# An eight-core decoder kernel: five edits to the order of its side work, padding mask moved from PE to GpSimd

## The chip, the cores and the metric

One Trainium2 chip, eight cores. Each core runs the same program on one of eight batch entries and reads the same weights from HBM. The time is device microseconds of the slowest core. Engines are named as in the profile: PE (TensorE), DVE (VectorE), ACT (ScalarE), POOL (GpSimd), SP (SyncE, which here issues nearly all loads).

## The reference, cut to what matters

Two decoder layers on x (8 x 128 tokens x 512), all in float32, each sublayer applied to a layer norm of x and added to x:

```python
x = x + L0_attn(layernorm(x), int4-like codes and scales)      # 32 heads of 128, 8 kv heads, causal, rotary
x = x + L0_xattn(layernorm(x), ctx, mask, position_bias, ...)  # returns its input plus attention
x = x + L0_ffn(...)                                            # 8 rank-64 experts, top 2 of a softmax gate
x = x + L1_attn(...)                                           # 32 heads of 16, 8 kv heads, causal
x = x + L1_xattn(layernorm(x), ctx, ...)                       # 32 heads of 128, 8 kv heads, biases
x = x + L1_ffn(...)                                            # dense 512x512 + one of three rank-16 adapters
```

L0_xattn normalizes its input once more (an RMS norm with weights) for the queries. Its scores are q k^T + position_bias[head], and where the mask is set the score is replaced by a very large negative value; then softmax and values. It returns "hidden_states + out", so the normalized x itself is added to x as well. L1_ffn picks an adapter by comparing the batch number with a list of starts.

## The kernel before, in words

Work goes in blocks of weights, 512 x 512 (1 MB of float32 or int32), in one fixed order (`ORDER`). The stages, by the names of the code: SELFATT, CROSS0 (L0_xattn), "moe", NARROW (L1_attn), CROSS1, "ffn". SELFATT, CROSS0 and CROSS1 run in eight steps of four heads; `step_blocks(layer, s)` lists the blocks of a step: in CROSS0 q of step s, k of s+1, o of s-2, v of s+1. SP loads blocks, two halves each, into five raw slots (`weights_raw`), as they come free.

*Code blocks (SELFATT).* DVE turns a tile of codes into weights, (code - 8) * scale (L1166). The scale row must stand on all partitions: PE broadcasts row r of `scales` (`broadcast_row`, L606) into a bank, ahead of the tile. `scales` is made from `scales_raw` by ACT (`scales_high_part`, L1076) and DVE (`scales_low`, L1400). At the very start ACT issues the loads of x and of the scale table; x is centered, PE transposes it (`norm`, L634), broadcasts the first scale rows and starts the first product.

*Other blocks.* Each weight is split in two parts of less precision for three products on PE (`product`, L147 and L152): ACT writes the high part (`stream.high`, L244, 128x1024 at a time), the low part is raw minus high. Of the four tiles of a CROSS0 block POOL does one (`low_gpsimd`, L252, 128x512) and DVE three, as one 512 and one 1024 wide (`low_vector`, L260); of later blocks POOL does two. Every engine's instructions are in order; `low(task)` on POOL and DVE works on blocks up to five ahead of the one named, and the five split slots (`weights_split`) are freed when PE has used a block.

*A CROSS0 step.* PE first puts the padding mask into the score bank (identR times `pad_add`, L739) and adds q k^T (L757). DVE adds the position bias from `head_mask[s % 3]` (L1284) when its load has landed and takes the row maximum (L1287); ACT takes the exponentials (L976); in the next step DVE normalizes (`probs`, L1300), PE transposes (L611), ACT copies to `probsT` (L967), PE multiplies with the values (L771). `pad_add` is made by DVE in SELFATT step 4. SP loads a bias of step s >= 3 into its buffer after DVE has read the one of step s-3.

*Norms.* DVE has the statistics, POOL the powers (L1546, L1547). At the norm ahead of CROSS0 DVE also adds the normalized x to x (L1229). `choose_adapter` (L1380 to L1384) is four small DVE operations after CROSS0's step 3. In "moe" DVE goes through a chain of small operations (L1440 to L1458: the two best experts and their shares) and scales the experts' hidden values (L1460), which PE then transposes (L611). PE runs products of no use (`stay_busy`, L624) where it would else wait, six of them ahead of that transpose.

## Time and profile before

| | |
|---|---|
| time, median of 3 runs | 405.85 us (405.48 to 445.57) |
| the profiled execution's own time | 407.72 us |
| its span (slowest core, 7) | 406.2 us |
| spans of cores 0 to 6 | 403.7, 400.0, 401.6, 401.4, 403.2, 401.3, 400.3 us |
| busy: PE, DVE, ACT, POOL | 92%, 74%, 59%, 36% of the span |
| mean DMA rate of core 7 | 220 GB/s, 89.44 MB |
| granted PE clock, mean of core 7 | 0.995 |

The time is that of the slowest core's span and about 1.5 us around it. Busy shares are averages over stages with different limits. In core 7's trace SELFATT ends at about 132 us, CROSS0 at about 262, NARROW at about 319, and CROSS1 at about 395.

### The profile page before, as it was taken

The page shows a single profiled execution, that of the slowest core. Times are in us where ns is not written, and L with a number is a line of the kernel's source. Part 1 is how long each engine was busy: PE and PEld are TensorE (multiplying, and loading weights), DVE is VectorE, ACT ScalarE, POOL GpSimd, SP SyncE. Part 2 cuts the span into 40 slices and gives each one's busy share as a digit, 9 for nine tenths or more (in the row PEclk, how much of TensorE's full clock was granted, in tenths as well). Part 3 has the DMA queues.
Part 4 walks back from the last instruction along what each step waited for, and adds up shares of the span by engine and source line. Part 5 has one row for each costly group of instructions (what it writes and reads, how often), then busy time and mean ns, then how long its engine had stood idle before and what let it go on. Part 6 is the DMA issues. An engine that isn't in the chain of part 4 may idle for free.

```text
span 406.2 us, 6487 instructions; the slowest of 8 cores (400.0 to 406.2 us)
## 1 busy us (share of the span) xinstructions
PE 374.8 (92%) x1722; PEld 269.1 (66%) x1722; DVE 300.8 (74%) x432; ACT 239.0 (59%) x542; POOL 147.7 (36%) x111
## 2 busy tenths in 40 slices
PE   1898999999999699889999999998899898999996
PEld 0554555555565588768787888776668667777774
DVE  0688676766474997979999999775795558887743
ACT  3110534344666757878659779466573368888530
POOL 0012111001323423435245367653800286765401
PEclk9999999999999989999999999999999999999999
DMA  6998799778777999999999999973365048980000
GB/s 173 264 284 256 218 280 239 245 257 260 233 218 234 296 294 277 308 341 304 273 275 304 329 277 323 221 288 104 105 209 155 1 132 259 257 273 14 2 0 26
DMA packets 28178, 89.44 MB, mean 220 GB/s; under 512 B 4288, under 2 KB 5056, under 8 KB 28144
## 3 DMA queue, kind: packets, MB, share of 16 engines
q1 hardware_dynamic: 27856, 88.52, 72.5%
q10 hardware_dynamic: 288, 0.52, 0.4%
q8 instruction: 15, 0.25, 0.3%
q14 instruction: 19, 0.16, 0.1%
HBM read 88.76 MB, written 0.26 MB: 219 GB/s over the span
## 4 chain that ended last, share of the span: by engine, by line
PE 67%; DMA 11%; DVE 10%; issue 5%; ACT 5%; DVEq 0%; POOL 0%; ACTq 0%; POOLq 0%; SPq 0%
PE proj_bank L147 10%; PE y_bank L163 9%; PE y_bank L147 7%; PE proj_bank L163 6%; PE proj_bank L152 5%; PE score_bank L757 4%; DMA weights_raw<-weights_o 4%; PE y_bank L152 3%; PE outT_bank L779 3%; DVE weights_split L260 3%; PE turn_bank L611 3%; DMA weights_raw<-weights_v 3%; PE probsT_bank L611 3%; ACT weights_split L244 2%; DMA weights_raw<-weights_k 2%
## 5 line engine op out<-in xcount | busy, mean ns | idle before, releaser
L252 POOL TENSOR_TENSOR weights_split<-weights_raw,weights_split 128x512 fp32r<-128x512 f32 x82 | 125.3, 1542 | 104.6 <-ACT weights_split L244 104.2
L260 DVE TENSOR_TENSOR weights_split<-weights_raw,weights_split 128x512 fp32r<-128x512 f32 (+1 forms) x89 | 123.2, 1422 | 11.0 <-ACT weights_split L244 9.1
L244 ACT ACTIVATE weights_split<-weights_raw 128x1024 fp32r<-128x1024 f32 x114 | 116.2, 1053 | 19.5 <-PE y_bank L152 7.9
L147 PE MATMUL proj_bank<-weights_split,contextT 128*128 128x512 f32 x160 | 43.6, 414 | 3.8 <-DVE weights_split L260 2.6
L163 PE MATMUL y_bank<-weights_raw,v_step 128*128 128x512 f32 x88 | 44.5, 604 | 0.0
L147 PE MATMUL proj_bank<-weights_split,xT 128*128 128x512 f32 x144 | 37.5, 402 | 1.4 <-DVE v_all L1391 1.0
L147 PE MATMUL y_bank<-weights_split,outT 128*128 128x512 f32 x144 | 36.8, 397 | 1.1 <-ACT outT L1119 0.6
L147 PEld LDWEIGHTS proj_bank<-weights_split,contextT 128*128 128x128 f32 x160 | 29.7, 192 | 12.3 <-issue 6.3
L1536 POOL TENSOR_TENSOR q_tok<-direct,crossed 128x512 f32<-128x512 f32 x9 | 11.8, 1308 | 70.2 <-DVE crossed L1245 69.8
L976 ACT ACTIVATE probs<-score_bank,neg_max 128x128 f32<-128x128 f32 x74 | 26.2, 367 | 13.5 <-DVE neg_max L1287 13.4
L147 PEld LDWEIGHTS y_bank<-weights_split,outT 128*128 128x128 f32 x144 | 26.6, 188 | 8.4 <-issue 2.3
L163 PE MATMUL proj_bank<-weights_raw,v_step 128*128 128x512 f32 x64 | 31.8, 592 | 0.0
L147 PEld LDWEIGHTS proj_bank<-weights_split,xT 128*128 128x128 f32 x144 | 25.7, 188 | 7.0 <-issue 2.3
L1287 DVE TENSOR_REDUCE neg_max<-score_bank 128x4 f32<-128x512 f32 (+1 forms) x19 | 12.8, 675 | 23.3 <-PE score_bank L757 21.7
L967 ACT ACTIVATE probsT<-probsT_bank 128x512 f32<-128x512 f32 (+1 forms) x24 | 13.8, 575 | 23.3 <-PE probsT_bank L611 23.3
L1003 ACT ACTIVATE qT<-turn_bank 128x512 f32<-128x512 f32 x17 | 10.1, 594 | 23.7 <-PE turn_bank L611 23.7
L163 PEld LDWEIGHTS y_bank<-weights_raw,v_step 128*128 128x128 f32 x88 | 16.6, 195 | 10.6 <-issue 9.3
L606 PE MATMUL proj_bank<-scales,row_choice 128*128 128x512 f32 x28 | 19.0, 679 | 4.9 <-DVE scales L1400 3.9
L1166 DVE SCALAR_TENSOR_TENSOR weights_raw<-weights_raw,proj_bank 128x512 f32<-128x512 int32 x28 | 19.1, 684 | 5.5 <-PE probsT_bank L606 2.4
L152 PE MATMUL proj_bank<-weights_split,contextT 128*128 128x512 f32 x80 | 22.5, 403 | 0.0
L1166 DVE SCALAR_TENSOR_TENSOR weights_raw<-weights_raw,turn_bank 128x512 f32<-128x512 int32 x28 | 19.1, 683 | 2.4 <-PE turn_bank L606 2.1
L152 PE MATMUL y_bank<-weights_split,outT 128*128 128x512 f32 x72 | 20.8, 411 | 0.0
(228 smaller groups left out, 652.7 us busy)
## 6 DMA issues: line engine op xcount, KB each, us to landing
weights_raw<-weights_q SPq DMA_DIRECT2D x50, 512.0 KB, 7.5
weights_raw<-weights_o SPq DMA_DIRECT2D x50, 512.0 KB, 5.8
weights_raw<-weights_k SPq DMA_DIRECT2D x24, 512.0 KB, 6.9
weights_raw<-weights_v SPq DMA_DIRECT2D x24, 512.0 KB, 8.5
head_mask<-in_position_bias SPq DMA_DIRECT2D x8, 256.0 KB, 7.3
head_mask<-in_scales SPq DMA_DIRECT2D x4, 256.0 KB, 7.0
weights_raw<-weights_moe_a SPq DMA_DIRECT2D x2, 512.0 KB, 6.4
weights_raw<-weights_moe_b SPq DMA_DIRECT2D x2, 512.0 KB, 6.9
```

Source lines behind the costliest of these rows:

```text
L147: pe.matmul(out, stationary(HI, kt), moving(part, kt), start=first and kt == 0 and part == HI, stop=False, skip_group_check=True)
L152: done = pe.matmul(out, stationary(LO, kt), moving(HI, kt), start=False, stop=last and kt == KT - 1, skip_group_check=True)
L163: done = pe.matmul(out, stationary(kt), moving(kt), start=first and kt == 0, stop=last and kt == KT - 1, skip_group_check=True)
L244: act.activation(self.split_tiles(n, HI, half * h, half * (h + 1)), self.raw_tiles(n, half * h, half * (h + 1)), ACT.Copy).then_inc(self.h ...
L252: pool.tensor_tensor(self.split_tiles(n, LO, t, t + 1), self.raw_tiles(n, t, t + 1), as_f32(self.split_tiles(n, HI, t, t + 1)), ALU.subtra ...
L260: dve.tensor_tensor(self.split_tiles(n, LO, a, z), self.raw_tiles(n, a, z), as_f32(self.split_tiles(n, HI, a, z)), ALU.subtract).then_inc( ...
L606: pe.matmul(bcast_bank(r), row_choice[:, row:row + 1].broadcast_to([128, 128]), scales[:, r // SCALE_ROWS, :], start=True, stop=True).then ...
L611: last = pe.transpose(bank[:, h * 128:(h + 1) * 128], tok[:, h * 128:(h + 1) * 128], ident[:])
L757: last = pe.matmul(bank[:, h * 128:(h + 1) * 128], qT[:, h, :], keys, start=not masks, stop=True, skip_group_check=True)
L967: act.activation(probsT[:, cols_of(heads)], turned_probs(layer, s, part)[0][:, cols_of(heads)], ACT.Copy)\
L976: last = act.activation(probs_slot(layer, s)[:, h * S:(h + 1) * S], src[:, h * S:(h + 1) * S], ACT.Exp, bias=neg_max[:, slot(layer, s), h: ...
L1166: dve.scalar_tensor_tensor(raw, raw.bitcast(I32), 8.0, row, ALU.subtract, ALU.mult)\
```

## The change

1. The scale table's first half is loaded by SP, behind ident and ahead of all weights, instead of by ACT behind x; ACT converts it before it centers x; PE broadcasts the first two scale rows ahead of its first transposes.
2. At the norm ahead of CROSS0 DVE no longer waits for the powers and no longer adds the normalized x; it does so (`add_normalized`) after step 7 of CROSS0.
3. `choose_adapter` moves from after CROSS0's step 3 to SELFATT's step 6.
4. In "moe" POOL holds back its last two tiles of the block that `low(("moe", "a", 0))` reaches until DVE has written the scaled hidden values.
5. In CROSS0 POOL adds `pad_add` to the position bias of a step, in place (`pad`), and DVE waits for that instead of for the load; PE's mask product is gone from CROSS0. pad(0) stands ahead of the norm, pad(s+1) after step s's tiles.

```diff
--- before.py
+++ after.py
@@ -329,7 +329,7 @@
         head_mask = sb("head_mask", [128, 3, G, S])
         scales_raw = head_mask[:, 0:2].rearrange("p s h k -> p s (h k)")
         mask_bytes = sb("mask_bytes", [128, S], U8)
-        pad_add = sb("pad_add", [128, S], F32R)
+        pad_add = sb("pad_add", [128, S])
         row_any = sb("row_any", [128, 1])
         small_raw = sb("small_raw", [128, KT, 2 * 128 + E + ADAPTERS * AR])
         small_w = sb("small_w", [128, 2, KT, 2 * 128 + E + ADAPTERS * AR], F32R)
@@ -440,7 +440,7 @@
         spread_loaded = [sem(f"scale_row_loaded{i}") for i in range(len(spread_rows))]
         context_high, context_ready = sem("context_high"), sem("context_ready")
         small_high, small_ready = sem("small_high"), sem("small_ready")
-        mask_ready = sem("mask_ready")
+        mask_ready, padded = sem("mask_ready"), sem("position_bias_padded")
         causal_ready = sem("causal_ready")
         act_read, dve_read = sem("projection_read_scalar"), sem("projection_read_vector")
         rotated, keys_rotated = sem("rotated"), sem("narrow_keys_rotated")
@@ -554,6 +554,7 @@
                     stream.load(sp, n + 1)
 
             sp.dma_start(ident[:], a["ident"]).then_inc(ident_loaded, 16)
+            sp.dma_start(scales_raw[:, 0, :], a["scales0"][0]).then_inc(scales_loaded[0], 16)
             load(2)
             for to, name in ((cos0, "cos0"), (sin0, "sin0")):
                 sp.dma_start(to[:], a[name]).then_inc(rope_loaded, 16)
@@ -724,7 +725,7 @@
 
             def scores(layer, s):
                 bank = score_bank(layer, s)
-                masks = layer != CROSS1
+                masks = layer in (SELFATT, NARROW)
                 if layer == NARROW and s >= 3:
                     pe.wait_ge(exped, at(layer, s - 3))
                 if masks:
@@ -732,11 +733,8 @@
                         pe.wait_ge(causal_ready, 2)
                     if layer == NARROW and s <= 1:
                         pe.wait_ge(kv1_ready, 3 + s)
-                    if (layer, s) == (CROSS0, 0):
-                        pe.wait_ge(mask_ready, 1)
                     for part, heads in parts(layer, s):
-                        added = pad_add[:].unsqueeze(1).broadcast_to([128, len(heads), S]) if layer == CROSS0 else causal4[:]
-                        pe.matmul(heads4(score_bank(layer, s, part))[:, heads.start:heads.stop], identR[:], added,
+                        pe.matmul(heads4(score_bank(layer, s, part))[:, heads.start:heads.stop], identR[:], causal4[:],
                                   start=True, stop=False, skip_group_check=True)
                 if layer == NARROW:
                     t, half = s // 2, s % 2
@@ -854,8 +852,10 @@
 
 
             pe.wait_ge(ident_loaded, 16)
+            for r in range(KT // 2):
+                broadcast_row(r)
             norm(NORM_OF[SELFATT])
-            for r in range(rows_until(-1)):
+            for r in range(KT // 2, rows_until(-1)):
                 broadcast_row(r)
             project((SELFATT, "k", 0))
             project((SELFATT, "v", 0))
@@ -1076,16 +1076,15 @@
                 act.activation(scales[:, stack, :], scales_raw[:, stack, :], ACT.Copy).then_inc(scales_high, 1)
 
             act.dma_start(x[:], a["x"]).then_inc(x_loaded, 16)
-            act.dma_start(scales_raw[:, 0, :], a["scales0"][0]).then_inc(scales_loaded[0], 16)
             act.wait_ge(half_set, 1)
             act.activation(std[:], minus_half[:], ACT.Copy)
+            scales_high_part(0)
             act.wait_ge(x_loaded, 16)
             act.activation(centered[:], x[:], ACT.Copy, scale=-1.0 / D, accum_out=neg_mean[:]).then_inc(mean_ready, 1)
             act.wait_ge(mean_ready, 1)
             for half in range(2):
                 cols = slice(half * D // 2, (half + 1) * D // 2)
                 act.activation(centered[:, cols], x[:, cols], ACT.Identity, bias=neg_mean[:]).then_inc(centered_ready, 1)
-            scales_high_part(0)
             act.wait_ge(centered_ready, 2)
             act.activation(direct[:], centered[:], ACT.Square, accum_out=sum_squares[:]).then_inc(squares_ready, 1)
             norm(NORM_OF[SELFATT])
@@ -1223,10 +1222,13 @@
                 done.then_inc(radicand_ready, 1)
                 if not low_first:
                     low_parts()
-                dve.wait_ge(factor_ready, number + 1)
-                if rms:
-                    dve.wait_ge(rstd_ready, 1)
-                    chain(dve.scalar_tensor_tensor(x[:], centered[:], rstd[:], x[:], ALU.mult, ALU.add), stats_step)
+                if not rms:
+                    dve.wait_ge(factor_ready, number + 1)
+
+            def add_normalized():
+
+                dve.wait_ge(rstd_ready, 1)
+                chain(dve.scalar_tensor_tensor(x[:], centered[:], rstd[:], x[:], ALU.mult, ALU.add), stats_step)
 
             def rotate(task):
 
@@ -1280,7 +1282,7 @@
                     scores = heads4(score_bank(layer, s, part))[:, some]
                     if layer == CROSS0:
                         masked = heads4(masked_scores[:])[:, some]
-                        dve.wait_ge(head_bias_loaded[s % 3], 16 * (s // 3 + 1))
+                        dve.wait_ge(padded, s + 1)
                         dve.tensor_tensor(masked, scores, head_mask[:, s % 3, some], ALU.add).then_inc(biased, 1)
                         dve.wait_ge(biased, at(layer, s, part) - STEPS)
                         scores = masked
@@ -1417,6 +1419,9 @@
                     dve.tensor_scalar(pad_add[:], mask_bytes[:], 1.0, -MASKED, ALU.subtract, ALU.mult)
                     dve.tensor_reduce(row_any[:], mask_bytes[:], AX.X, ALU.max).then_inc(mask_ready, 1)
                     dve.tensor_scalar(bias_q_scaled[:], bias_q[:], HD ** -0.5, None, ALU.mult)
+                if s == 6:
+                    dve.wait_ge(numbers_set, 2)
+                    choose_adapter()
             last_o = (SELFATT, "o", STEPS - 1)
             values_of_step(0)
             add_y(last_o)
@@ -1428,8 +1433,8 @@
 
             for s in range(STEPS + 1):
                 cross_attention_step(CROSS0, s)
-                if s == 3:
-                    choose_adapter()
+                if s == STEPS - 1:
+                    add_normalized()
             last_o = (CROSS0, "o", STEPS - 1)
             add_y(last_o, row_any[:])
             norm(NORM_OF["moe"])
@@ -1573,17 +1578,29 @@
                     pool.tensor_tensor(contextT[:, LO].rearrange("p k t -> p (k t)"), masked_scores[:],
                                        as_f32(contextT[:, HI].rearrange("p k t -> p (k t)")), ALU.subtract)\
                         .then_inc(context_ready, 1)
+            def pad(s):
+
+                if s == 0:
+                    pool.wait_ge(mask_ready, 1)
+                pool.wait_ge(head_bias_loaded[s % 3], 16 * (s // 3 + 1))
+                pool.tensor_tensor(head_mask[:, s % 3], head_mask[:, s % 3], pad_add[:].unsqueeze(1).broadcast_to([128, G, S]),
+                                   ALU.add).then_inc(padded, 1)
+
             low((CROSS0, "v", 0))
+            pad(0)
             norm(NORM_OF[CROSS0])
             low((SELFATT, "o", STEPS - 1), hold=2)
             low((CROSS0, "k", 1))
             for s in range(STEPS + 1):
                 for task in step_blocks(CROSS0, s):
                     low(task)
+                if s < STEPS - 1:
+                    pad(s + 1)
             norm(NORM_OF["moe"])
             low((CROSS0, "o", STEPS - 1))
-            for task in ("moe", "a", 0), (CROSS1, "k", 1):
-                low(task)
+            low(("moe", "a", 0), hold=2)
+            pool.wait_ge(hidden_ready, 1)
+            low((CROSS1, "k", 1))
 
             norm(NORM_OF[NARROW])
             low(("moe", "b", 0))
```

## Rows read from the trace of the kernel before

**Rows 1.** chain of waits of core 7, first 40 us (start, us, what); then VectorE's timeline
```profile
1.51 8.32 DMA head_mask<-in_scales
...
12.36 0.69 DVE L1166 SCALAR_TENSOR_TENSOR weights_raw<-weights_raw,proj_bank 128x512 f32<-128x512 int32 x1 [1.02 <-PE proj_bank L606]
```

**Rows 2.** DMA issues of the page: KB each, us to landing; landing of the first weights
```profile
x_stream<-in_x ACTq DMA_DIRECT2D x1, 256.0 KB, 3.9
...
DMA to landing us min/median/max: 7.7/7.7/7.7
```

**Rows 3.** VectorE's timelines of cores 1 and 2, in this order (start, us, what)
```profile
10.94 0.69 DVE L1166 SCALAR_TENSOR_TENSOR weights_raw<-weights_raw,proj_bank 128x512 f32<-128x512 int32 x1 [1.03 <-PE proj_bank L606]
48.34 0.69 DVE L1287 TENSOR_REDUCE neg_max<-score_bank 128x4 f32<-128x512 f32 x1 [2.88 <-PE score_bank L757]
...
10.55 0.69 DVE L1166 SCALAR_TENSOR_TENSOR weights_raw<-weights_raw,proj_bank 128x512 f32<-128x512 int32 x1 [1.03 <-PE proj_bank L606]
49.76 0.69 DVE L1287 TENSOR_REDUCE neg_max<-score_bank 128x4 f32<-128x512 f32 x1 [2.88 <-PE score_bank L757]
```

**Rows 4.** chain of waits of core 7 in CROSS0 (start, us, what)
```profile
138.32 1.71 DVE x_stream L1229
...
157.13 16.45 DMA weights_raw<-weights_o
...
199.29 1.08 DVE begun L1381
...
206.42 0.23 PE score_bank L739
```

**Rows 5.** VectorE's timeline of core 7, steps 4 to 7 of CROSS0
```profile
203.26 7.48 DVE L260 TENSOR_TENSOR weights_split<-weights_raw,weights_split 128x512 fp32r<-128x512 f32 x6
...
216.75 8.55 DVE L260 TENSOR_TENSOR weights_split<-weights_raw,weights_split 128x512 fp32r<-128x512 f32 x6
...
227.80 1.82 DVE L260 TENSOR_TENSOR weights_split<-weights_raw,weights_split 128x512 fp32r<-128x512 f32 x2
...
249.49 0.42 DVE L1284 TENSOR_TENSOR masked_scores<-score_bank,head_mask 128x256 f32<-128x256 f32 x1 [0.16 <-PE score_bank L757]
```

**Rows 6.** GpSimd's timeline of core 7, the same stretch
```profile
203.86 2.36 POOL L252 TENSOR_TENSOR weights_split<-weights_raw,weights_split 128x512 fp32r<-128x512 f32 x1 [1.07 <-ACT weights_split L244]
206.84 2.22 POOL L252 TENSOR_TENSOR weights_split<-weights_raw,weights_split 128x512 fp32r<-128x512 f32 x1 [0.62 <-ACT weights_split L244]
214.97 1.30 POOL L252 TENSOR_TENSOR weights_split<-weights_raw,weights_split 128x512 fp32r<-128x512 f32 x1 [5.92 <-ACT weights_split L244]
```

**Rows 7.** ScalarE's and PE's timelines of core 7, with the idle time before
```profile
212.22 0.40 ACT L976 ACTIVATE probs<-masked_scores,neg_max 128x128 f32<-128x128 f32 x1 [4.10 <-DVE neg_max L1287]
...
221.24 1.13 PE L771 MATMUL outT_bank<-probsT,v_step 128*128 128x128 f32 x8 [0.84 <-ACT probsT L967]
```

**Rows 8.** timeline of core 7, all engines, gate of the experts
```profile
269.59 0.29 DVE L1455 TENSOR_SCALAR share<-key,best_key,best 128x8 f32<-128x8 f32 x1
...
271.37 2.55 POOL L252 TENSOR_TENSOR weights_split<-weights_raw,weights_split 128x512 fp32r<-128x512 f32 x2 [2.18 <-ACT weights_split L244]
...
271.37 1.32 DVE L1455 TENSOR_SCALAR share<-key,best_key,best 128x8 f32<-128x8 f32 x1
...
272.65 1.55 PE L624 MATMUL score_bank<-causal,identR 128*128 128x512 f32 x6
...
272.80 1.14 DVE L1458 TENSOR_TENSOR shares<-share 128x8 f32<-128x8 f32 x1
...
274.12 0.75 DVE L1460 SCALAR_TENSOR_TENSOR direct<-proj_bank,inverse,shares 128x512 f32<-128x512 f32 x1 [0.18 <-DVE shares L1458]
...
275.02 0.63 PE L611 MATMUL turn_bank<-ident,direct 128*128 128x128 f32 x4 [0.81 <-DVE direct L1460]
```

**Rows 9.** page, costliest groups (busy us, mean ns)
```profile
L1536 POOL TENSOR_TENSOR q_tok<-direct,crossed 128x512 f32<-128x512 f32 x9 | 11.8, 1308 | 70.2 <-DVE crossed L1245 69.8
```

**Rows 10.** VectorE's timeline of core 7, tail of CROSS0
```profile
251.80 2.26 DVE L260 TENSOR_TENSOR weights_split<-weights_raw,weights_split 128x1024 fp32r<-128x1024 f32 x1
```

## The prediction

> **What bounds the kernel now.** I read the cores' spans first: the slowest core (7) sets the time, and it is up to 6 us behind the others. Then the chain of waits, then each engine's timeline where the change acts, then the same stretch on other cores.
>
> Three kinds of limit follow one another. In the **first 40 us** PE needs scales and weight codes. On core 7 the chain begins with the 8.32 us of the scale table's transfer; the first dequantized tile starts at 12.36 us [rows 1]. From there to about 132 us, the end of self attention, the chain is PE's work, with one more transfer in it before 32 us. In the **first half of CROSS0** (to 175 us) core 7's chain goes over a vector pass of 1.71 us and then a weight transfer of 16.45 us [rows 4]. In the **second half of CROSS0** the chain names PE mostly, but VectorE is as full: from 203.3 us to a wait of 0.16 us at 249.5 its timeline shows no idle entry [rows 5]. ScalarE waited 4.10 us for the row maximum of step 4, was then busy without a gap, and delivered probsT so late that PE idled 0.84 us [rows 7]. So lateness of VectorE reaches PE here. A reader should see two things: PE's 92% is an average, and an engine named in the chain may be only just ahead of another.
>
> **A measured price first: GpSimd beside VectorE.** In step 4 VectorE's six `low` pieces (three 512 and three 1024 columns wide) take 7.48 us. One pair, one of each size, takes 1.82 us alone (from 227.80, GpSimd idle) [rows 5], so three pairs would be 5.46. The 2.0 us more came with two GpSimd tiles, which themselves took 2.36 and 2.22 us where an undisturbed one takes 1.30 [rows 6]: 1.0 us of VectorE for each GpSimd pass of 128x512. GpSimd's nearest pass to the new one (two f32 inputs, f32 out, 128x512) takes 1.31 us [rows 9].
>
> That is also where the Trainium skill speaks against this change: "SBUF — State Buffer", section "Who interferes with whom", says that a VectorE instruction with two SBUF inputs contends with a GpSimd instruction that reads SBUF, and that the one that starts second is blocked until the first ends. By it a pad that starts first costs up to its whole 1.31 us instead of my 1.0 (the sum below would be 1.4 us longer), and one that starts second costs nothing. The trace agrees in kind: a 128x8 operation went from 0.29 to 1.32 us when it began with a GpSimd tile [rows 8].
>
> **The change part by part.**
>
> *Scales ahead of the weights.* The load moves from ScalarE's queue, behind x, to SyncE's, behind ident; two broadcasts go ahead of the transposes. x, as large and first in its queue, landed in 3.9 us [rows 2]; the scales, issued at about 1.45, should land at 5.5 to 6.5. From landing (1.51 + 8.32 = 9.83) to the first dequantized tile (12.36) core 7 takes 2.5 us [rows 1], which leads to some 8.5; but the first half block landed at 9.2 (issued at 1.50, 7.7 to landing [rows 2]) and has 256 KB more ahead of it now, so I estimate 9.8 for the first dequantized tile instead of 12.36: 2.5 us at most. The same bytes still come in, and two cores show what may remain: core 2 began 0.39 us before core 1 (10.55 against 10.94) and came to its second row maximum 1.42 us after it (49.76 against 48.34) [rows 3]. Its transfers came later, and the head start was gone. Bounds -2.5 and 0; I take **-1.0**, as core 7, which begins last, has more to win than those two. Behind the moved issue on SyncE the weight loads start about 0.45 us later, which is in the 9.8; ScalarE now converts the scales before it centers x, some 0.6 to 1.5 us later, still ahead of 9.8. If that cover goes, the first product starts up to 1 us later, inside the bound of 0.
>
> *The normalized term added later.* x += centered*rstd leaves the front of CROSS0 (1.71 us on the chain [rows 4]) and comes after step 7's work. GpSimd's pad(0) comes into the same front, beside two of VectorE's `low` pieces: +1.0. pad(1) and pad(2) may cost 0 to 2.0 us. What this leaves, -1.7 to +1.3, is in front of the 16.45 us transfer that decides on core 7. I take **0** with these bounds. At the tail there is nothing to hide it: row maxima, `low` at 251.80 for 2.26 us and then at once the sum's inverse and probabilities [rows 10]. It costs 0.7 us, the time of a like pass undisturbed (0.75 for three operands [rows 8]), up to 1.7 if a GpSimd tile lies beside it: **+0.7**.
>
> *The adapter choice moved.* Four small chained operations on VectorE, on the chain: "begun" took 1.08 us [rows 4], each of the other three at most the 0.3 of the first share [rows 8]: **-2.0**. In self attention's step 6 all four need about 1.2 us (four at 0.3, undisturbed); VectorE waits 2.88 us before a row maximum in such a step [rows 3], which takes them in: 0, or +1.2 without that cover.
>
> *The two held GpSimd tiles.* share and shares took 1.32 and 1.14 us beside a GpSimd tile, against 0.29 for the first share [rows 8]: 2.0 us on VectorE. But PE has its own six filler products to finish, from 272.65 on, and then idled only 0.81 us for the result [rows 8]. So **-0.8**, not 2.0. The held tiles belong to the narrow output block; behind them on GpSimd stands one block's tiles, of a block further on, and the weight load that their slot frees is for a layer that begins after the narrow one. Nobody waits.
>
> *Masks off PE, pads on GpSimd.* PE loses 0.23 us in each step [rows 4]: 1.8 us in eight steps, 0.9 in steps 4 to 7. GpSimd gets eight passes. pad(s+1) stands behind step s's tiles, as at 216.27 us for pad(5) (tile of 214.97 + 1.30) [rows 6], and is done well before the row maximum, which follows the six pieces (216.75 + 8.55 = 225.3 [rows 5]), so the new wait itself costs nothing; the tile queued behind it may slip a few tenths, and PE uses it some blocks later. The position biases are asked for more than a step before. But 216.27 to 217.6 is when VectorE runs probs and begins six `low` pieces (216.75, 8.55 us) [rows 5], all with two SBUF inputs, and these lie ahead of the row maximum. The same holds for pads 4, 6 and 7. As VectorE has no idle time to give up, each adds 1.0 us to the end of step 7: 4.0. pad(3) comes where VectorE has only about half such a stretch left: +0.6. Together **+4.6** (bounds 0 and 6.6, the latter all five at 1.31 us). PE's 0.23 us per step then shortens nothing: **0** (or -0.9).
>
> Sum: -1.0 + 0 + 0.7 - 2.0 - 0.8 + 4.6 + 0 = **+1.5 us**. The profiled execution took 407.72 (span 406.2 and 1.5 around it), 1.9 above the median of 405.85; so by the sum a profiled run would be 409.2 and the median 407.4. A change of under 2% (8.1 us) is about what a measurement of this kernel can't tell from no change, so this counts as no change.
>
> **Rivals.**
> 1. *VectorE's slack takes the pads.* By step 7 VectorE has caught up with PE's scores (the wait of 0.16 us [rows 5]), so it runs somewhat faster than PE, and without the adapter it starts less late. If that absorbs the pads, or GpSimd is the one that waits, then: -1.0 start, -0.7 front (1.7 - 1.0), -2.0, -0.9 masks, +0.7, -0.8 = -4.7: 401.2. For it: PE is the engine named in the chain. Against: VectorE doesn't idle for 46 us, and PE waits behind it in step 4.
> 2. *Slower: the pads are on the path everywhere.* Eight at 1.0 = 8.0, less 1.7 for the front, with no gain at the start, -2.0, +1.0 tail, -0.8: +4.5, 410.4. It decides once VectorE's delay exceeds what ScalarE can wait in the first three steps too. For it: VectorE's pass of 1.71 us is on the chain in this front too [rows 4], so it is not transfers alone. Against: the transfer of 16.45 us behind it.
> 3. *The scales come earlier and it doesn't help,* as transfers decide: the sum without the -1.0: 408.4. The opposite, the full 2.5, gives 405.9.
>
> **How the numbers follow.** Forecast 0.50, rival 1 0.22, rival 2 0.15, rival 3 0.13. The likeliest case alone spans 405 to 409.5. The range reaches to rival 1 and past rival 2: 400.8 to 411.5. Faster by over 2% (below 397.7) would need rival 1 and the whole 2.5 us at the start: 0.05. Slower by over 2% (above 414) needs rival 2 at 1.31 us a pad and a slow transfer: 0.03. Same 0.92.
>
> **What would show it.** First dequantized tile near 9.8 us, and the second row maximum about 1 us earlier against cores of before. No "begun" near 199 us. VectorE's six-piece groups 1 us longer in steps 4 to 6, with GpSimd's new 128x512 passes of 1.3 to 2 us beside them, and the interval between row maxima growing by about 1 us. PE idling before probsT products. share and shares near 0.3 us, PE's turn of "direct" straight after its fillers. I am wrong if VectorE shows idle time before the row maxima of steps 5 and 6 (rival 1), or if the chain in steps 0 to 2 goes over VectorE where it went over transfers (rival 2).

## The result and the profile after

The changed kernel took a median of 422.66 us over four executions (418.61 to 430.69), the kernel before 405.67 beside it: a ratio of 1.037 [1.031, 1.043]. My forecast was 407.4 and the range ended at 411.5; it missed by 15 us, on the side to which I had given 3 chances in 100. In a second measurement the same kernel had two undisturbed executions, 417.87 and 418.10, beside a mean of 407.6 before: 10.4 us more, a ratio of 1.026. The rest of the 17 us came and went between executions. (In some executions pairs of cores have a lower granted clock for a long stretch; undisturbed means an execution without such a pair, and none of the first four of the changed kernel was one.)

The profiled execution of the changed kernel took 422.76 us, its slowest core (7) 421.2. The cores differ more than before, and the clock goes with it (span, mean granted clock of TensorE):

```profile
core 4: 405.9 us, clock 0.994
core 5: 410.7 us, clock 0.990
core 6: 417.5 us, clock 0.918
core 7: 421.2 us, clock 0.917
```

Busy time by stretch (of length, PE, PEld, DVE, ACT, POOL, clock, DMA share, GB/s), core 7 first and then core 4:

```profile
160.00:200.00 40.00, 40.00 (x190) 34.19 (x189) 36.39 (x37) 30.09 (x50) 20.98 (x12) 0.81 0.98 299
200.00:250.00 50.00, 50.00 (x234) 43.04 (x234) 45.57 (x48) 39.70 (x73) 27.41 (x17) 0.81 0.92 275
```
```profile
160.00:200.00 40.00, 36.55 (x187) 29.26 (x185) 39.01 (x40) 32.31 (x56) 22.51 (x14) 1.00 0.98 319
200.00:250.00 50.00, 45.79 (x238) 37.72 (x239) 49.28 (x47) 36.31 (x65) 31.00 (x18) 0.97 0.94 282
```

Read these two together. On core 7 the granted clock stood at 0.81 of 2.4 GHz. From 170 us on every slice of 5 us up to 200, and those at 230 and 290, show 0.81 as well, so it was held there and is no mix with 1.2 GHz (before that, 0.69 from 160 to 165 and 0.90 from 165 to 170). PE had no idle time at all: PE set the steps. On core 4 the clock was full, PE had 4 us to spare in 50, and VectorE was busy for 49.28 of 50: VectorE set them. Core 4 is the kernel without the clock; its timeline answers to [rows 5], first VectorE, then GpSimd:

```profile
211.55 9.66 DVE L260 TENSOR_TENSOR weights_split<-weights_raw,weights_split 128x512 fp32r<-128x512 f32 x6
...
227.22 10.14 DVE L260 TENSOR_TENSOR weights_split<-weights_raw,weights_split 128x512 fp32r<-128x512 f32 x5
```
```profile
226.70 1.75 POOL L1586 TENSOR_TENSOR head_mask<-head_mask,pad_add 128x512 f32<-128x512 f32 x1
228.41 7.87 POOL L252 TENSOR_TENSOR weights_split<-weights_raw,weights_split 128x512 fp32r<-128x512 f32 x4
```

The six-piece group, 8.55 us before [rows 5], takes 9.66; the five-piece group behind it takes 10.14, and GpSimd's addition (L1586, 1.75 us) and four tiles fill it but for its last us.

What answers to the other rows. The first dequantized tile of core 7 [rows 1] came at 9.74 us, as forecast, but its second row maximum came at 52.63, where before it had come at 52.10 and the forecast had it 1 us earlier. The adapter's choice stands on the chain of waits of core 7, now in self attention:

```profile
109.42 1.12 DVE begun L1383
```

In the moe stage (core 4) share and shares are short, and PE turns "direct" with no idle time ahead of it, which answers to [rows 8]:

```profile
271.93 0.29 DVE L1460 TENSOR_SCALAR share<-key,best_key,best 128x8 f32<-128x8 f32 x1
272.32 0.17 DVE L1463 TENSOR_TENSOR shares<-share 128x8 f32<-128x8 f32 x1
...
273.63 2.52 POOL L252 TENSOR_TENSOR weights_split<-weights_raw,weights_split 128x512 fp32r<-128x512 f32 x2 [3.88 <-DVE direct L1465]
274.74 0.60 PE L612 MATMUL turn_bank<-ident,direct 128*128 128x128 f32 x4
```

### The profile page after: what moved, and what is told of

Read it like the earlier page. It is cut to its first block, busy times and chain, and to the rows that moved or that the text cites. A ratio compares the mean times of both kernels' runs of the same rounds, so it can differ in the third digit from the quotient of the medians.

```text
span 421.2 us, 6486 instructions; the slowest of 8 cores (405.9 to 421.2 us)
## 1 busy us (share of the span) xinstructions
PE 394.1 (94%) x1713; PEld 288.4 (68%) x1713; DVE 306.0 (73%) x432; ACT 241.7 (57%) x542; POOL 163.6 (39%) x119
## 4 chain that ended last, share of the span: by engine, by line
PE 77%; DMA 10%; DVE 7%; issue 3%; ACT 2%; SPq 0%; DVEq 0%; POOL 0%; ACTq 0%; POOLq 0%
PE proj_bank L147 14%; PE y_bank L147 9%; PE y_bank L163 8%; PE proj_bank L152 8%; PE score_bank L755 5%; PE proj_bank L163 4%; PE y_bank L152 4%; PE turn_bank L612 4%; DMA weights_raw<-weights_v 4%; DMA weights_raw<-weights_k 4%; PE probsT_bank L612 3%; PE outT_bank L777 3%; PE proj_bank L625 3%; DVE weights_split L260 2%; DMA weights_raw<-weights_o 2%
## 5 line engine op out<-in xcount | busy, mean ns | idle before, releaser
L252 POOL TENSOR_TENSOR weights_split<-weights_raw,weights_split 128x512 fp32r<-128x512 f32 x82 | 128.0, 1576 | 97.3 <-ACT weights_split L244 92.1
L260 DVE TENSOR_TENSOR weights_split<-weights_raw,weights_split 128x512 fp32r<-128x512 f32 (+1 forms) x89 | 131.1, 1511 | 10.6 <-ACT weights_split L244 8.9
L147 PE MATMUL proj_bank<-weights_split,contextT 128*128 128x512 f32 x160 | 45.9, 430 | 0.7 <-DVE weights_split L260 0.7
L163 PE MATMUL y_bank<-weights_raw,v_step 128*128 128x512 f32 x88 | 43.5, 592 | 0.0
L147 PE MATMUL proj_bank<-weights_split,xT 128*128 128x512 f32 x144 | 39.9, 421 | 1.2 <-DVE v_all L1393 1.0
L147 PE MATMUL y_bank<-weights_split,outT 128*128 128x512 f32 x144 | 39.0, 416 | 0.9 <-ACT outT L1118 0.6
L147 PEld LDWEIGHTS proj_bank<-weights_split,contextT 128*128 128x128 f32 x160 | 32.4, 208 | 8.5 <-issue 2.5
L147 PEld LDWEIGHTS y_bank<-weights_split,outT 128*128 128x128 f32 x144 | 29.0, 204 | 8.0 <-issue 1.7
L147 PEld LDWEIGHTS proj_bank<-weights_split,xT 128*128 128x128 f32 x144 | 27.4, 202 | 7.0 <-issue 2.3
L152 PE MATMUL proj_bank<-weights_split,contextT 128*128 128x512 f32 x80 | 23.8, 423 | 0.0
L1552 POOL TENSOR_TENSOR factor<-var_eps,minus_half 128x1 f32<-128x1 f32 x5 | 2.7, 549 | 53.6 <-DVE var_eps L1217 53.4
L152 PE MATMUL y_bank<-weights_split,outT 128*128 128x512 f32 x72 | 22.1, 432 | 0.0
```

Of the source, the lines that this page charges most:

```text
L147: pe.matmul(out, stationary(HI, kt), moving(part, kt), start=first and kt == 0 and part == HI, stop=False, skip_group_check=True)
L152: done = pe.matmul(out, stationary(LO, kt), moving(HI, kt), start=False, stop=last and kt == KT - 1, skip_group_check=True)
L163: done = pe.matmul(out, stationary(kt), moving(kt), start=first and kt == 0, stop=last and kt == KT - 1, skip_group_check=True)
L252: pool.tensor_tensor(self.split_tiles(n, LO, t, t + 1), self.raw_tiles(n, t, t + 1), as_f32(self.split_tiles(n, HI, t, t + 1)), ALU.subtra ...
L260: dve.tensor_tensor(self.split_tiles(n, LO, a, z), self.raw_tiles(n, a, z), as_f32(self.split_tiles(n, HI, a, z)), ALU.subtract).then_inc( ...
```

## The experiments

Sixteen kernels in four jobs, each job on a chip of its own and beside the kernel before (medians 407.5 to 408.4 us there). Ratios are of undisturbed executions, with 95% intervals; those of e5 and e8 hold one other execution each (without it 1.026 and 1.017). A measure that needs no median is the interval between the starts of the row maxima of CROSS0's steps, read on one core of each profile (us):

| kernel, core | 0-1 | 1-2 | 2-3 | 3-4 | 4-5 | 5-6 | 6-7 | sum |
|---|---|---|---|---|---|---|---|---|
| before, 1 | 13.39 | 13.69 | 16.92 | 15.93 | 14.55 | 13.97 | 10.04 | 98.5 |
| the four changes (e1), 5 | 14.48 | 14.42 | 16.92 | 14.57 | 14.60 | 13.97 | 10.38 | 99.3 |
| additions alone (e2), 1 | 14.51 | 15.71 | 16.98 | 16.04 | 15.67 | 16.15 | 11.95 | 107.0 |
| additions in GpSimd's idle time (e9), 1 | 14.58 | 14.41 | 18.02 | 17.03 | 14.56 | 13.97 | 9.77 | 102.3 |
| additions behind the bias addition (e10), 2 | 14.29 | 14.39 | 16.93 | 15.93 | 14.56 | 13.97 | 9.77 | 99.8 |
| changed kernel, 7 (clock 0.81) | 15.31 | 14.70 | 18.07 | 14.57 | 16.32 | 16.32 | 12.98 | 108.3 |
| changed kernel, 4 | 13.28 | 15.41 | 17.57 | 15.67 | 15.67 | 16.15 | 11.91 | 105.7 |

In the kernel before, e2, e9 and e10 the intervals from step 2 on repeat within 0.05 us on all eight cores; steps 0 to 2 differ by core (transfers), in e2 by 0.4 us at most. The core shown of e1 is one of its fast ones: on its cores 2, 3 and 4 the interval 1-2 was 18.04, 17.34 and 19.06.

**First job: which half of the change.** e1: the four changes without GpSimd's additions.

> The four other changes without the pads; the mask product stays on PE. In the changed kernel six of eight cores show a granted clock of 0.81 from about 164 to 327 us and the two others none, and self attention's last step is 1.2 us longer on all. Theory A (the pads bring both the vector-bound steps and the clock level): no core at 0.81 in that stretch, steps 5 and 6 of CROSS0 back at 14.6 and 14.0 us between row maxima, time 403 to 405 (start -1, adapter -2.0 +1.2, hold -0.8, tail +0.7). Theory B (one of these four brings the clock level, by what it does ahead of 164 us): 0.81 from about 164 us on some cores, time 411 or more.

Measured 1.0034 [1.0000, 1.0068], no 0.81 stretch.

e2: the additions alone (with the mask's product off PE).

```diff
-                        dve.wait_ge(head_bias_loaded[s % 3], 16 * (s // 3 + 1))
+                        dve.wait_ge(padded, s + 1)
...
+                if s < STEPS - 1:
+                    pad(s + 1)
```

> Only the pads on GpSimd and the mask product taken from PE. Theory A: as the changed kernel, 0.81 on most cores from about 164 us, the wait of PE for the probabilities of step 0 (2.8 to 3.4 us) there too, time 418 to 424; on a core without it, steps of 15.7 us. Theory B: clock 1.0 after 150 us, steps of 15.6 us, time 409 to 412.

Measured 1.0174 [1.0114, 1.0234].

e3: no additions, and no mask product on PE; the padding mask is left out wholly.

```diff
-                masks = layer != CROSS1
+                masks = layer in (SELFATT, NARROW)
```

> The padding mask is left out of CROSS0 altogether: no product on PE, no pass on GpSimd. It prices the 0.23 us of PE per step. If the second half of CROSS0 is bound by VectorE, the time is that of before (within 0.5 us); if by PE, 0.9 to 1.8 us less. By theory A the clock stays at 1.0 after 150 us; should 0.81 appear here, then PE's own density would be what brings it and not GpSimd.

Measured 0.9973 [0.9937, 1.0009]. Eight products of 0.23 us left PE, and on seven of eight cores the steps from 3 on took what they took before, but for the last (9.77 for 10.04). VectorE, not PE, sets them.

e4: additions on GpSimd and the mask product on PE both.

```diff
+                pool.tensor_tensor(head_mask[:, s % 3], head_mask[:, s % 3], as_f32(pad_add[:]).unsqueeze(1).broadcast_to([128, G, S]),
```

> GpSimd adds the mask to the position bias as in the change, and PE keeps its mask product as well (the mask is added twice). It prices the pads alone. Theory A: as the run with the pads alone, within 2 us, 0.81 on most cores. If a denser PE brings the clock level, then 1.0 here after 150 us and 409 to 412 us.

Measured 1.0172 [1.0122, 1.0221], on seven of eight cores step for step the intervals of e2. So PE's side of the edit is worth nothing here, and the additions cost about 1.7%.

**Second job: do the halves add up, and whose is the clock?** e5 is the changed kernel again.

> The changed kernel once more, in the same job as the three below. The four changes alone gave a ratio of 1.003 and the additions of the mask alone 1.017, which multiply to 1.021; the changed kernel gave 1.037. Theory: the two lots together make TensorE idle some 3 us ahead of the probabilities' product of CROSS0's step 0, and from there its clock stands at a mean of 0.81 for some 160 us on most cores: the ratio is again 1.030 to 1.043, with the 0.81 stretch on at least four cores of the profile. Rival, it was a property of those executions and not of the kernel: 1.015 to 1.026 and no 0.81 stretch on more than two cores.

Measured 1.0302 [1.0219, 1.0384], and 1.026 by the two undisturbed executions. Its profile, of one of them, has no 0.81 stretch on any core: the rival of this expectation. e6, e7 and e8 add one of the four to e2: the start, the adapter's choice, and the x addition with the hold.

```diff
+            sp.dma_start(scales_raw[:, 0, :], a["scales0"][0]).then_inc(scales_loaded[0], 16)
             load(2)
```

> The additions of the mask with the new order at the start only (scales ahead of the weights); adapter, tail and moe stage as before. The start shifts the stages ahead of CROSS0 and nothing after. If the 0.81 stretch comes from how the start places the stages: 1.030 to 1.043. If not, as the additions alone: 1.012 to 1.023, intervals of CROSS0's row maxima 14.5, 15.7, 17.0, 16.0, 15.7, 16.15, 11.9 us.

Measured 1.0164 [1.0119, 1.0210].

```diff
+                if s == 6:
+                    dve.wait_ge(numbers_set, 2)
+                    choose_adapter()
...
-                if s == 3:
-                    choose_adapter()
```

> The additions of the mask with the adapter's choice moved to SELFATT's step 6 only. The choice costs 1.16 us in SELFATT's last step and gives 1.39 back in CROSS0's step 3 to 4 when the additions are not there. Theory: with the additions VectorE still sets the steps, so the sum is as without the pads, -0.2 us beside the additions alone: 1.012 to 1.023, step 3 to 4 falling from 16.0 to 14.6 to 15.7. Rival, the later VectorE at SELFATT's end delays the probabilities of CROSS0's step 0, TensorE idles some 3 us there and its clock falls to a mean of 0.81 behind it: 1.030 to 1.043.

Measured 1.0209 [1.0169, 1.0250]; step 3 to 4 is 15.66, not 14.56. The traces show why the relief is gone. In e2 (core 1, first fence) the addition of step 3 lay beside the choice's last operation and a copy, and the six pieces took 7.50 us. In e7 (core 1) the choice is gone, the addition lies against the pieces, and they take 9.66.

```profile
199.86 1.30 POOL L1578 TENSOR_TENSOR head_mask<-head_mask,pad_add 128x512 f32<-128x512 f32 x1
202.88 7.50 DVE L260 TENSOR_TENSOR weights_split<-weights_raw,weights_split 128x512 fp32r<-128x512 f32 x6
```
```profile
204.66 1.75 POOL L1579 TENSOR_TENSOR head_mask<-head_mask,pad_add 128x512 f32<-128x512 f32 x1
205.18 9.66 DVE L260 TENSOR_TENSOR weights_split<-weights_raw,weights_split 128x512 fp32r<-128x512 f32 x6
```

```diff
+                if s == STEPS - 1:
+                    add_normalized()
...
+            low(("moe", "a", 0), hold=2)
+            pool.wait_ge(hidden_ready, 1)
```

> The additions of the mask with the addition of x put in CROSS0's tail and the narrow work of the moe stage held back; start and adapter as before. Theory: +7 us from the additions, the sum from tail to the sum of the moe stage -0.9 (add in the tail +1.06, behind it -2.13, hold -1.0 more counted from the parts): 1.010 to 1.020, no 0.81 stretch. Rival, the clock falls with this half of the changes: 1.030 to 1.043.

Measured 1.0187 [1.0136, 1.0239]. Together the additions and the addition of x cost more in the tail than apart. From the last step's first row maximum to CROSS0's sum e12 (x alone) takes 13.6 us and e2 11.65, 0.9 less than before; in e5 it takes 13.2 us on three cores and 14.8 on five, in e8 on four and four. Where it takes 14.8, PE has idled 2.9 us for the probabilities instead of 1.4, and then its clock is at the 1.2 GHz level. PE of core 7 of e5, its stretch behind that wait, then the same on core 6 (columns as above):

```profile
259.53 0.66 PE L612 MATMUL probsT_bank<-ident,probs 128*128 128x128 f32 x2 [2.88 <-DVE probs L1302]
259.50:262.50 3.00, 2.97 (x8) 2.37 (x9) 2.37 (x2) 0.39 (x1) 1.02 (x1) 0.50 0.84 258
```
```profile
262.56 0.41 PE L612 MATMUL probsT_bank<-ident,probs 128*128 128x128 f32 x2 [1.41 <-DVE probs L1302]
262.50:265.50 3.00, 2.94 (x16) 2.48 (x17) 2.38 (x2) 0.77 (x2) 1.06 (x1) 1.00 1.03 395
```

All five cores of e5 with the longer wait show this drop, none of the other three; six products of no use (`stay_busy`) take 2.6 to 2.9 us for 1.64. Why PE comes earlier to this wait on some cores isn't known.

The long stretch of 0.81 clock is another thing, and belongs to none of the three edits. It lowers a core's mean clock to about 0.92. That mean stood on 9 of 16 pairs of cores in the four executions of the first measurement of the changed kernel, on 1 of 16 in e5, and on 0 to 2 pairs of each other kernel, with and without additions. Nor does PE's idle time ahead of CROSS0's step 0 explain it. On core 1 PE idled 3.34 us ahead of the probabilities' product in e5's profile and the clock fell to 0.64 and 0.68, and came back to 1.00 (columns as in the stretches above):

```profile
156.97 1.08 PE L612 MATMUL probsT_bank<-ident,probs 128*128 128x128 f32 x4 [3.34 <-DVE probs L1302]
```
```profile
155.00:160.00 5.00, 3.03 (x13) 2.70 (x14) 3.46 (x6) 1.59 (x3) 0.00 (x0) 0.64 0.99 319
160.00:165.00 5.00, 5.00 (x23) 4.51 (x23) 3.99 (x5) 3.87 (x5) 3.92 (x2) 0.68 0.98 283
165.00:170.00 5.00, 5.00 (x26) 4.09 (x25) 4.90 (x8) 4.43 (x12) 2.21 (x2) 1.00 0.99 258
```

In the profile of the first measurement core 3 idled 3.39 us at the same place (153.76 us), its clock fell to 0.66, rose to 0.96 in the next 5 us and then stood at 0.81. The same idle time, two outcomes.

**Third job: what an addition costs, and where.** e2 on core 1, in the order of time. Between its row maxima at 226.76 and 242.91:

```profile
231.54 1.76 POOL L1578 TENSOR_TENSOR head_mask<-head_mask,pad_add 128x512 f32<-128x512 f32 x1
232.06 1.79 DVE L260 TENSOR_TENSOR weights_split<-weights_raw,weights_split 128x512 fp32r<-128x512 f32 x1
233.25 7.87 POOL L252 TENSOR_TENSOR weights_split<-weights_raw,weights_split 128x512 fp32r<-128x512 f32 x4
```
```profile
232.06 10.14 DVE L260 TENSOR_TENSOR weights_split<-weights_raw,weights_split 128x512 fp32r<-128x512 f32 x5
```

The same step of the kernel before, core 1:

```profile
225.14 7.97 DVE L260 TENSOR_TENSOR weights_split<-weights_raw,weights_split 128x512 fp32r<-128x512 f32 x5
...
225.84 8.43 POOL L252 TENSOR_TENSOR weights_split<-weights_raw,weights_split 128x512 fp32r<-128x512 f32 x4 [1.17 <-ACT weights_split L244]
```

The first piece (512 columns) takes 1.79 us beside the addition; alone it takes 0.69. Which engine begins first decides. Before, GpSimd idled 1.17 us for ScalarE there, and VectorE's first two pieces lost nothing, the second because it began 0.10 us ahead of GpSimd's tile; the tile took 2.27 us instead of 1.3:

```profile
225.74 1.21 DVE L260 TENSOR_TENSOR weights_split<-weights_raw,weights_split 128x1024 fp32r<-128x1024 f32 x1
225.84 2.27 POOL L252 TENSOR_TENSOR weights_split<-weights_raw,weights_split 128x512 fp32r<-128x512 f32 x1 [1.17 <-ACT weights_split L244]
```

With the addition in front, each of the five pieces begins while a GpSimd instruction runs. Such a piece ends later by what that instruction still has to run, less 0.13 us: on core 1 of the two kernels this holds for all 89 pieces that began so (1.11 us at most), and the 37 that began ahead of GpSimd lost nothing. Three pieces lost 1.1 us before, five do now: 2 x 1.1 = 2.2, and the group grew by 10.14 - 7.97 = 2.17. One addition costs two pieces: the one that begins behind it, and the one that begins behind the next tile, which now starts with no idle time before it.

Two kernels test that, with the additions elsewhere in GpSimd's order and nothing else of the change.

```diff
+                *ahead, last = step_blocks(CROSS0, s)
+                for task in ahead:
+                    low(task)
+                if s < STEPS - 1:
+                    pad(s + 1)
+                low(last)
```

> The additions of the mask alone (no other change), each placed one tile earlier in GpSimd's order: behind the fourth low-part tile of its step, where GpSimd sat idle 5.3 to 5.9 us waiting for ScalarE, and not behind the fifth, where VectorE begins five low-part pieces. Same 1.75 us of work, same data. Theory, an addition costs what VectorE's low-part pieces lose beside it (10.14 us for five where before they took 7.97): here only VectorE's last piece of 1.2 us lies beside it, so a step costs +0.5 to +1.2 in place of +1.1 to +2.2: ratio 1.005 to 1.013. Rival A, GpSimd's queue is the cost (VectorE or TensorE waits for its tiles, later by 1.75 us each): the fifth tile has 5 us of slack here, the cost is nil: 0.997 to 1.004. Rival B, it is the wait of VectorE's bias addition for the padded bias, or the work itself wherever it lies: 1.012 to 1.023 as before.

Measured 1.0107 [1.0035, 1.0178]. The late steps are back, and steps 2-3 and 3-4 each lose 1.1, where e2 lost 0.1: in e2 a wait of 0.65 us for PE in the first went away, and the choice's operations stood beside the addition in the second.

```diff
+                    pool.wait_ge(biased, at(CROSS0, s) - STEPS)
                     pad(s + 1)
```

> As the last, and GpSimd also waits for the bias addition of the step before, so that the addition of the mask lies beside VectorE's row maxima (0.69 us) and its two copies out of PSUM (0.68 us each) and ends as VectorE's next low-part pieces begin. Theory (VectorE's low-part pieces lose beside GpSimd, operations that read PSUM do not: beside a GpSimd tile the copy of the keys took 0.68 us as ever): step intervals back to those of before, 14.6, 14.0 and 10.0 at the end, ratio 0.996 to 1.004. Rival, row maxima and copies lose as well: +1 us a step, 1.010 to 1.018.

Measured 1.0049 [1.0018, 1.0079]. Core 1, GpSimd's addition and VectorE beside it, then VectorE's group behind:

```profile
227.71 1.28 POOL L1578 TENSOR_TENSOR head_mask<-head_mask,pad_add 128x512 f32<-128x512 f32 x1 [1.89 <-DVE masked_scores L1281]
```
```profile
227.61 0.69 DVE L1284 TENSOR_REDUCE neg_max<-masked_scores 128x4 f32<-128x512 f32 x1
228.21 0.68 DVE L1265 TENSOR_TENSOR outT<-outT_bank,outT 128x512 fp32r<-128x512 f32 x1
...
232.90 7.97 DVE L260 TENSOR_TENSOR weights_split<-weights_raw,weights_split 128x512 fp32r<-128x512 f32 x5
```

The same work on the same engine, begun 0.1 us after the row maximum's start instead of 4.8 us, costs VectorE nothing: the row maximum takes 0.69, the sum that reads PSUM 0.68, the addition itself 1.28 instead of 1.76, the group 7.97. The Trainium skill says as much ("SBUF — State Buffer", section "Who interferes with whom"): on trn2 a tensor_reduce never contends with GpSimd, and an instruction with at most one SBUF input doesn't either, outside the two-port modes; the 0.69 and 0.68 agree. The ratio is just above the expected 0.996 to 1.004. What is left of the cost is ahead of row maximum 0 (1.2 us on the mean of the cores, with pad(0) in it) and in steps 0 to 2, where the additions still stand beside low pieces: 5.57 us for four on core 2, where before they took 4.67.

e11: the hold alone.

> The kernel before with the one change that GpSimd holds two low-part tiles of the moe stage back until the hidden layer is done. Nothing else. In the four together the time from CROSS0's sum to the sum of the moe stage fell from 17.3 to 16.3 us, and I put that down to this hold. If it is the hold alone: 16.3 here, ratio 0.996 to 0.999. If it is the addition of x out of that stretch: 17.3 here, ratio 0.999 to 1.001, and 16.3 in the next kernel.

Measured 0.9970 [0.9940, 1.0001]; it went as expected: from CROSS0's sum to the moe stage's sum 16.3 us, the hidden layer 2.0 earlier (9.6 after the sum, before 11.6), on all eight cores.

e12: the addition of x alone.

> The kernel before with the addition of the normalized x in CROSS0's last step in place of behind its sum. Nothing else. From the parts: last row maxima to CROSS0's sum +1.06 us (12.5 to 13.6), CROSS0's sum to the hidden layer -2.1 (11.6 to 9.5). If the stretch from the sum to the sum of the moe stage keeps the -2.1 (17.3 to 15.2), net -1.0, ratio 0.996 to 0.999. If that stretch is set by something else and the -2.1 becomes a wait (17.3 to between 16.3 and 17.3), net 0 to +1.06: ratio 0.999 to 1.004.

Measured 1.0056 [1.0014, 1.0098]. From CROSS0's sum the hidden layer stayed at 11.6 and the moe stage's sum at 17.3: the 2 us that this expectation gave to the edit were the hold's. At the tail it costs more than its 0.74 us. Core 1 of e12, then of the kernel before:

```profile
249.05 0.74 DVE L1232 SCALAR_TENSOR_TENSOR x_stream<-centered,rstd,x_stream 128x512 f32<-128x512 f32 x1
...
250.23 0.97 DVE L1303 TENSOR_TENSOR probs<-probs,inv_sum 128x256 f32<-128x256 f32 x1
```
```profile
248.08 0.43 DVE L1300 TENSOR_TENSOR probs<-probs,inv_sum 128x256 f32<-128x256 f32 x1
```

It pushes the probabilities beside a GpSimd tile (0.97 for 0.43): from the last step's row maximum to CROSS0's sum 13.65 for 12.53 us, with 0.35 more in the interval ahead.

**Fourth job: the rest.** e13 takes the two gains: the hold, and the adapter's choice where VectorE waited 2.71 us for PE at NARROW's end.

```diff
             turned_low(NARROW)
+            dve.wait_ge(numbers_set, 2)
+            choose_adapter()
             add_y((NARROW, "o", 0))
```

> The kernel before with GpSimd's hold in the moe stage (-1.0 us from CROSS0's sum to the sum of the moe stage) and with the adapter's choice behind NARROW's last turned tile, where VectorE sat idle 2.71 us for TensorE's product; all else as before. Theory: 1.39 us leaves CROSS0's step 3 (interval 15.95 to 14.56), and the choice, some 1.4 us, is hidden in the 2.71: -2.4 us in all, ratio 0.992 to 0.996. Rival, VectorE gives the 1.39 back at the next wait for TensorE or a transfer, or the choice is not hidden: -1.0 us or less, 0.996 to 1.000.

Measured 0.9957 [0.9936, 0.9979], faster than both kernels. There the four operations take 0.16 us each and VectorE still waits 1.84 us behind them (core 5):

```profile
313.12 0.16 DVE L1381 TENSOR_TENSOR begun<-batch_number,starts_f 128x4 f32<-128x4 f32 x1
...
315.66 0.69 DVE L1179 SCALAR_TENSOR_TENSOR x_stream<-y_bank,x_stream 128x512 f32<-128x512 f32 x1 [1.84 <-PE y_bank L152]
```

e14: the changed kernel whole, with e10's place for the additions (e10's diff).

> The changed kernel whole, with the additions of the mask at the cheap place (one tile earlier and behind the bias addition of the step before), nothing else altered. Theory, what the changed kernel loses is VectorE's low-part pieces beside the additions, so it comes down to the four changes (1.003) and the additions at that place (1.005): 1.004 to 1.013, CROSS0's intervals from step 3 on 14.6, 14.6, 14.0 and about 10.1. Rival, the lots together cost something of their own (the 0.81 stretch on at least two pairs of cores, or the wider spread through SELFATT): 1.015 to 1.030.

Measured 1.0084 [1.0053, 1.0116]. Some 7 of the 10.4 us were the place of the additions. Of the 3.4 us left, 2.6 stand in the tail (15.1 us on the mean of the cores, before 12.5), where PE again idles 2.8 us on five cores.

e15 and e16: the start alone and the adapter's choice alone (the diffs of e6 and e7).

> The kernel before with the new order at the start alone. VectorE's first dequantized tile comes 1.5 to 3 us earlier (8 to 10 us for 10.6 to 12.6). My forecast put -1.0 us on it: ratio 0.996 to 0.999. Rival, the stage waits for its weights anyway and the gain is given back by the second row maxima: those at 48 to 53 us as before, ratio 0.999 to 1.003.

Measured 0.9986 [0.9960, 1.0012]. What there is of a gain doesn't come from the start: the second row maximum came at 50.4 us on the mean of the cores, before at 49.7. It stands in the moe stage, 16.3 us for 17.3 on all eight cores, where "share" began 0.15 us ahead of GpSimd's tile and not with it (1.33 us in the kernel before, core 4). What shifted it isn't known. Core 4 of e15:

```profile
266.62 0.29 DVE L1457 TENSOR_SCALAR share<-key,best_key,best 128x8 f32<-128x8 f32 x1
266.77 2.56 POOL L252 TENSOR_TENSOR weights_split<-weights_raw,weights_split 128x512 fp32r<-128x512 f32 x2 [2.33 <-ACT weights_split L244]
```

That is the same 1.0 us that the hold takes: e1, with both, has 16.3 us there too.

> The kernel before with the adapter's choice in SELFATT's step 6 alone. My forecast took that place as half covered and put -0.8 us on the move. From the parts: SELFATT's last interval 10.42 to 11.58 us, CROSS0's step 3 to 4 15.95 to 14.56: net -0.2, ratio 0.998 to 1.001. By the forecast: 0.997 to 0.999, the last interval of SELFATT at most 11.0.

Measured 0.9993 [0.9966, 1.0021]. Self attention's last operations on core 2 show why the move gains nothing: the choice stands behind the wait, not in it, and "begun" meets another GpSimd operation besides (VectorE, then GpSimd).

```profile
104.30 0.69 DVE L1287 TENSOR_REDUCE neg_max<-score_bank 128x4 f32<-128x512 f32 x1 [4.68 <-PE score_bank L757]
104.91 0.38 DVE L1380 CAST starts_f<-starts_i 128x4 f32<-128x4 int32 x1
105.39 1.12 DVE L1381 TENSOR_TENSOR begun<-batch_number,starts_f 128x4 f32<-128x4 f32 x1
```
```profile
105.22 1.27 POOL L1574 TENSOR_TENSOR contextT<-masked_scores,contextT 128x512 fp32r<-128x512 f32 x1
```

## Why the prediction was wrong

Step by step, forecast against measured (us):

| step | forecast | measured |
|---|---|---|
| start | -1.0 | nothing seen at the start: second row maximum at 50.3 on the mean of the six profiles with it, 50.4 of the twelve without; e15's -0.6 (interval reaching past 0) is the moe stage's |
| front of CROSS0, x out, pad(0) in | 0 | x out, mean of the cores of e12: 1.5 earlier at row maximum 0, 1.2 of it gone by step 2; pad(0) in e2 +0.9 |
| x added in the tail | +0.7 | +1.5 (1.1 + 0.35); beside the additions +1.6 on three cores and +3.1 on five (e5 against e2) |
| adapter | -2.0 and 0 | -1.4 and +1.2; beside the additions -0.4 and +1.2 |
| hold | -0.8 | -1.0, the same 1.0 that e15 has without it |
| pad(1), pad(2) | 0 | about +3 in e2 (1.1 + 2.0), 0.9 of which is given back behind step 7 |
| pads 3 to 7 | +4.6 (0 to 6.6) | +5.4 in e2 (0.1, 0.1, 1.1, 2.2, 1.9) |
| masks off PE | 0 | 0 (0.3 in the last step) |
| clock | no term | 1.2 GHz for some 3 us in the tail on five cores of e5's profile (in the +3.1); 0.81 on six cores in the first |

**Where the miss lies.** The sum said +1.5, the undisturbed executions +10.4. Of the 8.9 between them, 2.5 are the additions (4.6 forecast, 7.1 in e2), 4.5 the four other changes (-3.1 forecast, +1.4 in e1), and 1.9 what both cost only together. The intervals leave each of the three uncertain by 1.4 us or more.

**The first step that failed** is "each adds 1.0 us" with its neighbour "pad(1) and pad(2) may cost 0 to 2.0 us ... I take 0". The mechanism was right: e10 shows that the price is what VectorE's low pieces lose beside GpSimd, and e3 that PE's slack is no cover. The late steps' total was near by compensation: two additions cost 0.1, for reasons of their steps, and two cost about 2. I had read the 1.0 off a stretch with idle time between GpSimd's tiles, and priced an addition as one more pass; it also closes the gap ahead of the next tile, so it costs none, one or two pieces, 0.1, 1.1 or 2.2 us, by which engine begins first. The prediction has that order beside its sum (a pad that starts second costs nothing), but didn't follow it down the row of pieces. And I let a transfer of 16.45 us [rows 4] on the slowest core cover the front; only core 7 shows it (interval 1-2 16.17 us, the others 13.67 to 14.49), and pad(1) and pad(2) cost about 3. Together e2 cost about 7 us (1.0174 of 408), not 4.6.

**The second failed step** is the adapter, -2.0 forecast and -0.3 by e16. In [rows 3] VectorE waits 2.88 us *before* a row maximum, and I took this wait as cover. The choice is written behind it, ahead of VectorE's dequantizing: +1.16 in the last interval of self attention (115.88 - 104.30 = 11.58, before 10.42 on the same core). And its gain at CROSS0's step 3 shrank from 1.39 to 0.38 once the additions stood there: step 3-4 with the additions is 16.04 with the choice in it (e2) and 15.66 without (e7), core 1 of both, as the choice had kept the addition off the low pieces.

**The third** is x in the tail: +0.7, "up to 1.7 if a GpSimd tile lies beside it". A tile did lie beside the probabilities, and e12 cost 1.0056 of 408, 2.3 us. Beside the additions PE's wait grew to 2.9 us on half of the cores or more, and the clock fell with it. **The fourth** is the start's -1.0: the first dequantized tile came 2.5 us earlier on the mean (9.6 for 12.1), and the second row maximum didn't.

**Rivals.** The nearest was rival 2, the additions on the path everywhere, 410.4; it had the place right and kept the price of 1.0 each. VectorE's slack (rival 1) fell: no idle time before the row maxima of steps 5 and 6, where VectorE sets the step. Rival 3 was right in what it says: the scales come earlier and it doesn't help. Its 408.4 is no better than the forecast.

**What the terms leave.** e2's 7.1 us, the four changes' 1.4 and the 1.0 that the adapter's move loses beside the additions make 9.5 of the 10.4 measured in e5's undisturbed executions. The 0.9 left is inside the intervals, and the tail can hold it: 13.2 or 14.8 us where e1 (13.6) and e2 (0.9 less than before) would make 12.7. The four changes alone (e11, e12, e15, e16) sum to 0.2 us; e1's 1.4 counts the moe stage's 1.0 once and not twice. What is left of it shows as a spread of the cores: the mean span of all cores stayed (404.0 us in e1, 404.1 in the kernel before), while the slowest stood 4.2 us above it, where in the kernel before it stood 2.4 to 2.9 (e5 3.8, e14 3.9). Which of the four edits spreads them wasn't settled.

The rest of the first measurement (17.0 us between the medians, about 15 by its ratio) came with the 0.81 stretch. On cores that had it a full step took 16.32 us instead of 15.67 to 16.15, bound by PE (eight products 2.10 us for 1.87). Why it came on most pairs there and rarely elsewhere stays open; the runs say only that neither the kernel nor the idle time alone brings it (the four jobs ran on four chips, so a property of the first measurement's chip isn't excluded). The Trainium skill ("TensorE: Matmul & The Clock Gate", section "Seeing it yourself") tells of a peak-current limiter that takes a whole die to 13/16 of the clock, 1.95 GHz. The level agrees, 0.81; the extent doesn't: in the profile cores 6 and 7 were held and cores 4 and 5 of the same die were not. It was no term and no rival of mine, and should have been one of the bounds for eight busy cores.

## What to carry to other kernels

Price an operation moved to GpSimd by the VectorE instructions that will begin while it runs, one by one, and count the idle gap that it closes as well; then choose its place by them. Here the same eight additions cost 1.7% beside low pieces and 0.5% beside row maxima and PSUM reads. A wait covers only what is issued ahead of the instruction that waits, so read on which side of it the moved work will stand. When two edits touch the same step, ask what sets that step once both are in. And where a small edit seems to gain, look in which stretch it gained: the start's 0.6 us stood in another stage, and the hold had them already.

## What the runs showed of the hardware that I had not expected

What VectorE loses beside GpSimd doesn't hang on the width of its piece: 128x512 went from 0.69 to 1.79 us, 128x1024 from 1.21 to 2.31. It is the time that the GpSimd instruction still had to run when the piece began, less 0.13 us, and nothing where the piece began first. Core 1 of e2, a wide piece with GpSimd idle and one that began 1.2 us before a GpSimd tile's end:

```profile
224.84 1.21 DVE L260 TENSOR_TENSOR weights_split<-weights_raw,weights_split 128x1024 fp32r<-128x1024 f32 x1
...
239.90 2.31 DVE L260 TENSOR_TENSOR weights_split<-weights_raw,weights_split 128x1024 fp32r<-128x1024 f32 x1
```

A very small operation pays nearly the same: "begun", 128x4, takes 0.16 us at NARROW's end, 1.12 in self attention and 1.08 in CROSS0 [rows 4], both times beside a GpSimd operation.

PE's clock fell to the 1.2 GHz level for some 3 us behind 2.9 us of idle PE in the tail and not behind 1.4 us, on the eight cores of e5 without exception, and it cost 1.6 us of the path. In e14 2.8 us brought it on three of five cores.
